# Window attention: queries placed by transfers, masked probabilities moved off VectorE

## The diff under test

The image is loaded as it lies in memory, in whole rows; two rows are loaded again below it, and GpSimd copies two columns per row so that the shifted windows can be read with a fixed stride. The query weights are laid out so that each head's high and low parts fill 16 partitions of their own; VectorE then makes one query tile (`q_s`, all 128 partitions), and eight transfers per step on SyncE's queue write each head's 16 partitions into its place of `qx`, whose other places were zeroed once. The masked probabilities are made by ScalarE (high part) and GpSimd (low part), each in two instructions. GpSimd's steps are unrolled, and the order of the stages is changed.

```diff
+        def load_rows(eng, b, slot, name, lo, hi, at):
             for half in range(2):
...
+                eng.dma_start(img[C * half:C * half + C, slot, at * WD:(at + hi - lo) * WD],
+                              x[b, :, lo:hi, :].rearrange("c y x -> c (y x)")).then_inc(S[name], 16)
...
+        def place_queries(eng, g):
+            eng.wait_ge(S["q_lo"], g + 1)
+            if g >= 2:
+                eng.wait_ge(S["s_done"], g - 1)
+            else:
+                eng.wait_ge(S["zeroed"], 2)
+            for h in range(NH):
+                rows = slice(h * QROWS, (h + 1) * QROWS)
+                eng.dma_start(qx[g % 2][rows, h * WIN:(h + 1) * WIN, :].rearrange("p j w -> p (j w)"),
+                              q_s[rows, :, :].rearrange("p j w -> p (j w)")).then_inc(S["qx_placed"], 16)
...
+            for g in range(AB):
+                place_queries(sp, g)
+                if g == 0:
+                    sp.wait_ge(S["xs_lo"], 2 * 2)
+                    load_image(sp, 1)
+                if g % ABB == ABB - 1 and 2 <= g // ABB + 2 < B:
+                    sp.wait_ge(S["xs_lo"], 2 * (g + 1))
+                    load_image(sp, g // ABB + 2)
...
+            def wrap_columns(n, slot, last):
...
+                nc.gpsimd.tensor_copy(strip[:, 0:ny, :], body[:, WS // 2:last, 0:2]).then_inc(S["strip"], 1)
+                pool.wait_ge(S["strip"], 2 * n + 1)
+                nc.gpsimd.tensor_copy(after[:, WS // 2:last, 0:2], strip[:, 0:ny, :]).then_inc(S["strip"], 1)
...
+            def pair_low(g, u):
+                pool.wait_ge(S["pt_lo"], g + 1)
+                if past(g, 2):
+                    pool.wait_ge(S["o_done"], g - 1)
+                for w in range(2):
+                    nc.gpsimd.tensor_scalar(px_part(u % 2, 1, w), by_window(pt_l), pair_m[:, w:w + 1], None,
+                                            ALU.mult).then_inc(S["px_lo"], 1)
+            attn_steps([(low_part, 5), (pair_low, 5), (normalise, 4), (shift, 3), (k_low, 2), (take_tokens, 0)], None)
-            attn_steps([(low_part, 5), (normalise, 4), (shift, 3), (k_low, 2), (take_tokens, 0)], pool.Fori)
...
-            def spread(g, u):          # ScalarE
-                for h in range(ACT_HEADS):
-                    ins = nc.scalar.activation(qx[u % 2][:, :, h, :], q3, ACT.Copy, scale=head_m[:, h:h + 1])
...
+            def pair_high(g, u):
+                act.wait_ge(S["pt_hi"], g + 1)
+                if past(g, 2):
+                    act.wait_ge(S["o_done"], g - 1)
+                for w in range(2):
+                    nc.scalar.activation(px_part(u % 2, 0, w), by_window(pt_h), ACT.Copy,
+                                         scale=pair_m[:, w:w + 1]).then_inc(S["px_hi"], 1)
...
-            attn_steps([(p_high, 5), (q_high, 2), (k_high, 2), (v_high, 5), (spread, 2), (o_high, 6), (exp, 3)], act.Fori)
+            attn_steps([(q_high, 2), (k_high, 2), (p_high, 5), (pair_high, 5), (v_high, 5), (o_high, 6), (exp, 3)], act.Fori)
...
             def q_low(g, u):           # VectorE
                 dve.wait_ge(S["q_hi"], g + 1)
-                nc.vector.scalar_tensor_tensor(q_s[C:P, :], ps_q[C:P], bias_q[C:P, :], q_s[C:P, :], ALU.add,
+                if past(g, 1):
+                    dve.wait_ge(S["qx_placed"], g * (NH * 16))
+                nc.vector.scalar_tensor_tensor(q_s[:, :, :].rearrange("p j w -> p w j"), ps_q.rearrange("p (w j) -> p w j", j=WIN),
+                                               bias_q[:, :], q_m[:, :].rearrange("p (w j) -> p w j", j=WIN), ALU.add,
                                                ALU.subtract).then_inc(S["q_lo"], 1)
-            def spread(g, u):
-                for h in range(ACT_HEADS, NH):
-                    ins = nc.vector.tensor_scalar(qx[u % 2][:, :, h, :], q3, head_m[:, h:h + 1], None, ALU.mult)
-            def pairs(g, u):
-                for w in range(2):
-                    ins = nc.vector.tensor_scalar(px[u % 2][:, :, :, :, w, :].rearrange("p l n a q -> p (l n a) q"),
-                                                  pt[:, :, :].rearrange("p l (n q) -> p (l n) q", q=WIN),
-                                                  pair_m[:, w:w + 1], None, ALU.mult)
-            attn_steps([(sums, 4), (scores, 3), (reciprocals, 4), (q_low, 2), (maxima, 3), (pairs, 5),
-                        (replicate, 4), (spread, 2), (turn, 4), (v_low, 5), (o_low, 6)], dve.Fori)
+            attn_steps([(q_low, 2), (sums, 4), (reciprocals, 4), (replicate, 4), (scores, 3), (maxima, 3),
+                        (turn, 4), (v_low, 5), (o_low, 6)], dve.Fori)
...
             def s(g, u):               # TensorE
-                pe.wait_ge(S["qx_dve"], g + 1)
-                pe.wait_ge(S["qx_act"], g + 1)
+                pe.wait_ge(S["qx_placed"], g * (NH * 16) + NH * 16)
...
-                    q = qx[u % 2][:, w, :, :].rearrange("p h q -> p (h q)")
+                    q = qx[u % 2][:, :, w]
```

More of the change, by code:

```diff
@@ L38 @@
 MASKED = -1e30
+IMG_SLOT = (HT + 3) * WD
 TINY = float(np.finfo(np.float32).tiny)
@@ L57, in swin_linattn_moe @@
         wst = sb("first_consts", [P, first.shape[1]])
-        _, _, _, w2_f, _, bias_q, bias_k, head_m, pair_m, bias_v, b2_bc = \
-            places(wst, [P, P, C, C, E, 1, 1, NH, 2, P, C])
+        _, _, _, w2_f, _, bias_q, bias_k, low_rows, bias_q_low, pair_m, bias_v, b2_bc = \
+            places(wst, [P, P, C, C, E, 1, 1, 1, 1, 2, P, C])
         wpk_h = sb("weights_h", [P, 3 * P + E], F16)
@@ L78, in swin_linattn_moe @@
         one_rows = sb("one_rows", [P, P], F16)
-        img = sb("img", [P, 2 * HT, WD])
+        img = sb("img", [P, 2, IMG_SLOT])
+        strip = sb("strip", [P, HT, 2])
         xs = [sb(f"xs{i}", [P, AT], F16) for i in range(4)]
@@ L83, in swin_linattn_moe @@
         k_h, k_l = sb("k_h", [P, AT], F16), sb("k_l", [P, AT], F16)
-        q_s = sb("q_s", [P, AT], F16)
+        q_s, q_m = sb("q_s", [P, WIN, NW], F16), sb("q_m", [P, AT], F16)
         spread_buf = sb("spread_buf", [P, 4, NW * P], F16)
-        qx = [spread_buf[:, i, :].rearrange("p (w h q) -> p w h q", h=NH, q=WIN) for i in range(2)]
+        qx = [spread_buf[:, i, :].rearrange("p (j w) -> p j w", w=NW) for i in range(2)]
         sc = [sb(f"sc{i}", [P, AT]) for i in range(2)]
@@ L89, in swin_linattn_moe, with px_part, by_window @@
         prt = sb("prt", [P, AT])
-        pt = sb("pt", [P, 2, AT], F16)
-        pt_h, pt_l = pt[:, 0, :], pt[:, 1, :]
+        pt_h, pt_l = sb("pt_h", [P, AT], F16), sb("pt_l", [P, AT], F16)
         px = [sb(f"px{i}", [P, 2, NP, 2, 2, WIN], F16) for i in range(2)]
+        def px_part(u, part, w):
+            return px[u][:, part, :, :, w, :].rearrange("p n a q -> p (n a) q")
+        def by_window(buf):
+            return buf[:, :].rearrange("p (n q) -> p n q", q=WIN)
         vx = [spread_buf[:, 2 + i, :].rearrange("p (n a c) -> p n a c", a=2, c=P) for i in range(2)]
@@ L133, in swin_linattn_moe @@
         flat = img[:, :, :].rearrange("p a b -> p (a b)")
+        FB1 = HT * WD
         w1_f = flat[:, 0:E * HID]
         f2_f = flat[:, E * HID:E * HID + E * NM * C]
-        fb1_f = flat[C:P, HT * WD:HT * WD + E * HID]
-        fb2_f = flat[:, HT * WD + E * HID:HT * WD + E * HID + E * C]
+        fb1_f = flat[C:P, FB1:FB1 + E * HID]
+        fb2_f = flat[:, FB1 + E * HID:FB1 + E * HID + E * C]
         ps = ctx.enter_context(nc.psum_tensor("ps", [P, 8 * 512], F32))
@@ L153, in swin_linattn_moe @@
         ps_y, ps_gate = bank(7)[:, 0:NT * C], bank(6)[:, NT * C:NT * C + NT * E]
-        ACT_HEADS = 5
         def ps_t1(u):
@@ L180, in o_dst @@
             return buf[:, bass.ds(g * AT + ip * AT // 2, AT // 2)].rearrange("p (a j b) -> p j a b", a=WS, b=WS)
-        names = ("consts tables late vx_zero img_top img w_hi split xs_ready xs_lo xrep_ready k_hi k_lo q_hi q_lo qx_dve qx_act "
+        names = ("consts tables late zeroed img_top img0 img1 strip w_hi split xs_ready xs_lo xrep_ready k_hi k_lo q_hi q_lo qx_placed "
                  "qk_done v_done s_done o_done v_hi v_lo sc_ready max_ready shift_ready exp_ready sum_ready rec_ready "
-                 "norm_ready pt_ready pt_hi pt_lo px_ready o_hi o_lo sbias zeros "
+                 "norm_ready pt_ready pt_hi pt_lo px_hi px_lo o_hi o_lo sbias zeros "
                  "h_done h_ready lstats lmean lveps lrstd lnorm lhi llo t_done t_copied g_done "
@@ L193, in swin_linattn_moe @@
         block = ctx.enter_context(nc.Block())
-        TOP = 4 * WS
-        def load_rows(eng, b, name, pieces):
-            s = WS // 2
+        TOP = 4 * WS + WS // 2
+        QROWS = P // NH
+        def load_rows(eng, b, slot, name, lo, hi, at):
             for half in range(2):
[L202 to L206, removed]
-        def load_image(eng, b):
[L209 to L215, removed]
+                eng.dma_start(img[C * half:C * half + C, slot, at * WD:(at + hi - lo) * WD],
+                              x[b, :, lo:hi, :].rearrange("c y x -> c (y x)")).then_inc(S[name], 16)
```

(94 more changed lines are left out.)

## The program it belongs to

```python
qkv = xt @ w1.T + b1
qkv = jnp.roll(qkv.reshape(b, ht, wd, c, 3), (-ws // 2, -ws // 2), axis=(1, 2))
# ... into windows of 16 tokens: Q, K, V of shape (b, heads, rows, columns, 16, 8)
wei = jnp.einsum('bhijpe,bhijqe->bhijpq', Q, K) / scale + bias      # bias: position and shift masks
attn = jax.nn.softmax(wei, axis=-1)
out = jnp.einsum('bhijpq,bhijqe->bhijpe', attn, V)
```

## Where the time went without the edit

| what | before |
|---|---|
| time, median of 3 | 762.32 us |
| span of the profiled execution | 760.5 us |
| busy over the span: TensorE, VectorE, ScalarE, GpSimd | 582.8, 698.6, 554.2, 559.7 us |
| chain that ended last, by engine | VectorE 35%, GpSimd 24%, issue 21%, TensorE 9%, ScalarE 6% |
| packets under 512 bytes, of all | 71129 of 72008 |
| first conversion of the third step's tokens starts | 21.16 us |
| issue of one transfer on SyncE's queue (the identity matrix) | 0.43 us |
| a store of 128 KB, from issue to landing | 1.9 us |
| GpSimd's passes in one step, from 151.75 us on | 1.03, 0.95, 1.09, 1.18, 0.81 (two conversions), 1.19 (two low parts) us |

### Profiler output for the unedited kernel

The page is one execution under the profiler, slowest core; times in us unless marked ns, Lnnn a source line. Parts: engine busy times, 40 slices in busy tenths (PEclk is TensorE's granted clock), DMA queues, the critical chain, the costliest instruction groups (busy, mean ns, idle before and its releaser), DMA issues.

```text
span 760.5 us, 30045 instructions
## 1 busy us (share of the span) xinstructions
PE 582.8 (77%) x10894; PEld 438.2 (58%) x10894; DVE 698.6 (92%) x1925; ACT 554.2 (73%) x1228; POOL 559.7 (74%) x768
## 2 busy tenths in 40 slices
PE   2566666666666556764599999999999999999995
PEld 1355555555555555663366666666666666666664
DVE  4799999999999989996499999999999999999994
ACT  3788888888888754541278887888788878887884
POOL 5766666666666426665178888888888888888887
PEclk9966766656666565555599999999999999999999
DMA  8945009000001300000000000000000000000000
GB/s 118 106 46 46 2 0 84 0 0 0 0 0 44 84 2 1 0 1 0 1 3 16 11 7 11 10 7 7 14 7 7 7 14 7 7 7 14 8 10 12
DMA packets 72008, 13.69 MB, mean 18 GB/s; under 512 B 71129, under 2 KB 71130, under 8 KB 71770
## 3 DMA queue, kind: packets, MB, share of 16 engines
q1 hardware_dynamic: 71962, 13.05, 12.4%
HBM read 9.84 MB, written 3.21 MB: 17 GB/s over the span
## 4 chain that ended last, share of the span: by engine, by line
DVE 35%; POOL 24%; issue 21%; PE 9%; ACT 6%; SPq 2%; POOLq 1%; DVEq 1%; DMA 0%; ACTq 0%
POOL yc L481 11%; POOL acc L487 9%; DVE xrep L655 5%; DVE px L708 4%; DVE ln_n L304 4%; DVE spread_buf L685 3%; DVE o_l L698 2%; DVE hl L857 2%; SPq L205 2%; DVE spread_buf L661 2%; DVE smax L280 2%; POOL xt L314 2%; DVE ssum L666 2%; PE ps L901 2%; ACT hh L604 2%
## 5 line engine op out<-in xcount | busy, mean ns | idle before, releaser
L857 DVE SCALAR_TENSOR_TENSOR hl<-ps,hh 128x512 f16<-128x512 f32 (+1 forms) x400 | 259.3, 668 | 6.0 <-ACT hh L604 2.7
L604 ACT ACTIVATE hh<-ps 128x512 f16<-128x512 f32 (+1 forms) x400 | 232.8, 587 | 37.8 <-PE ps L1042 37.4
L1057 PE MATMUL ps<-f_h,hh 128*128 128x64 f16 x1600 | 181.9, 193 | 18.4 <-DVE hl L857 18.3
L1057 PEld LDWEIGHTS ps<-f_h,hh 128*128 128x128 f16 x1600 | 147.4, 98 | 76.5 <-DVE hl L857 39.1
L1059 PE MATMUL ps<-f_h,hl 128*128 128x64 f16 x1600 | 182.0, 193 | 0.0
L1058 PE MATMUL ps<-f_l,hh 128*128 128x64 f16 x1600 | 181.9, 193 | 0.0
L1058 PEld LDWEIGHTS ps<-f_l,hh 128*128 128x128 f16 x1600 | 143.9, 98 | 19.7
L481 POOL TENSOR_TENSOR yc<-ye,comb 128x256 f32<-128x256 f32 (+1 forms) x200 | 130.3, 652 | 29.0 <-ACT ye L612 11.1
L1041 PE MATMUL ps<-xa,w_h 128*128 128x512 f16 (+1 forms) x400 | 151.0, 377 | 0.0
L1042 PE MATMUL ps<-xb,w_l 128*128 128x512 f16 (+1 forms) x400 | 150.4, 376 | 0.0
L1059 PEld LDWEIGHTS ps<-f_h,hl 128*128 128x128 f16 x1600 | 144.2, 98 | 0.0
(11 more groups left out here) (147 smaller groups left out, 1616.4 us busy)
## 6 DMA issues: line engine op xcount, KB each, us to landing
img<-in_x SPq DMA_DIRECT2D x6, 729.0 KB, 7.6
out_dram<-acc SPq DMA_DIRECT2D x24, 128.0 KB, 1.9
img<-in_x SPq DMA_DIRECT2D x2, 513.0 KB, 7.0
img<-in_f SPq DMA_DIRECT2D x1, 1024.0 KB, 4.9
img<-in_f SPq DMA_DIRECT2D x1, 512.0 KB, 6.8
img<-in_fb SPq DMA_DIRECT2D x1, 512.0 KB, 8.5
img<-in_x SPq DMA_DIRECT2D x2, 216.0 KB, 4.2
img<-in_x SPq DMA_DIRECT2D x14, 27.0 KB, 6.3
```

Of the source, the lines that this page charges most:

```text
L604: nc.scalar.activation(hh[e % 2][:, m, 0:n], z_src(e, m, n), ACT.Relu).then_inc(S["h_hi"], 1)
L857: nc.vector.scalar_tensor_tensor(hl[e % 2][:, m, 0:n], z_src(e, m, n), 0.0, hh[e % 2][:, m, 0:n], ALU.max, ALU.subtract).then_inc(S["h_lo" ...
L1057: nc.tensor.matmul(dst, hi, f2_h[:, f * NM + m, :], start=False, stop=False, skip_group_check=True)
```

## Measured

Slower: a run takes 13.3% more time than it did.

The kernel takes 863.76 us (863.49 to 864.74, 4 runs) against 762.07 us before, measured beside it: a ratio of 1.133, interval 1.132 to 1.135. It is 101.7 us slower.

What follows compares the result with a forecast made beforehand. The prediction took GpSimd to bound the attention steps at 8.45 us instead of VectorE's 9.19, saving 21 us over 28 steps, with image-load gains and charges cancelling: 762 - 20 = 742 us, 8 in 10 between 727 and 763.

Steps and rivals of the forecast that it cites:

- GpSimd as the limit, at 8.45 us a step: Attention steps: GpSimd replaces VectorE as limit, 8.0 to 8.2 us plus 0.3 us gaps, against 9.19; 21 us go over 28 steps.
- Two masked passes on GpSimd, estimated at 0.85 to 1.0 us each: GpSimd's attention step: two added 448-column masked passes, priced from a subtraction and a conversion, 1.7 to 2.0 us together.
- The pass on VectorE that makes the query tile: VectorE's query subtraction in each attention step: grows from 64 to 128 partitions at the same 448 columns, priced at nothing.
- Placement of the queries by eight transfers, 5.5 us, inside a step: Query transfers: 0.43 us an issue and about 2 us to land, fitting because the scores use them a step later.
- the one way to a slower kernel that the forecast named: Placement outlasting a step holds TensorE's scores: a 9.6 us step gives about 774 us; slower by over 0.2% had chance 0.15.
- Contiguous loads, to start the third step some 3 us sooner: Image loads: contiguous loading starts the second pair of steps some 3 us sooner, cancelled by the charge for later loads.
- The forecast charged each image load 1 to 2 us: Placement queue: each of three later image loads stands ahead of a placement, costing 1 to 2 us each.
- VectorE lost what was said: VectorE's attention step: loses two masked multiplies (1.57 us) and three query spreads (0.92 us), about 9.0 to 6.5 us.
- ScalarE is busy 5.9 us for 5.5: ScalarE's attention step: loses five spreads of 655 ns, gains two passes of that size, 7.3 down to about 5.5 us.

## Afterwards

### Why the prediction was wrong

**The main cause.** The forecast was 742 us (727 to 763), faster; the kernel takes 863.8 us. The changed kernel's attention step, 12.4 us against 9.0 before, is one circle of dependences through the fixed orders of three engines (keys and probabilities are kept as a high and a low f16 part): the keys' low part on GpSimd, the scores on TensorE, the key passes and then the probabilities' high part on ScalarE, then on GpSimd the probabilities' low part, two masked passes and the softmax's multiplication (the normalisation) and subtraction (the shift), all ahead of the next key low part. Putting the probabilities ahead of the key passes on ScalarE, and nothing else, took the kernel from 863.8 to 802.8 us. That is 61 of the 102 us. It took the order and the lengths together: the same late order of ScalarE's passes, put into the kernel before, cost 0.3% (763.9 against 761.9 us), and there the circle's links add up to about 7.6 us, with scores of 1.5 us and no masked passes on GpSimd, under VectorE's step of 9.2 us.

**GpSimd as the limit, at 8.45 us a step.** This is the step that failed. The forecast added up each engine's passes and took the largest sum as the step. GpSimd's passes did become the largest sum (8.9 us busy in the step from 206.49 to 219.13 us), but the engine idled 3.6 us more in each step behind ScalarE. The new stage orders stood in the diff and were not followed from engine to engine.

**Two masked passes on GpSimd, estimated at 0.85 to 1.0 us each.** They take 1.40 us each. Per step that is 2.8 us instead of 1.7 to 2.0, and 2.75 us of it stands in the circle. The estimate from a subtraction of the same width and a conversion of half the width did not hold for a masked pass.

**What was not priced.** Two lengths stood at nothing in the forecast. The queries now lie with 28 elements (56 bytes) between the columns that TensorE loads as weights. A weight load rose from 101 to 167 ns on average, and the scores of a step from about 1.5 to 3.6 us. The clock is not the reason: in two stretches at the same granted clock of 0.50 (1.2 GHz), 150.15 to 151.60 us before and 206.65 to 210.10 us after, the loads of one step took 104 and 162 ns at the median. With half the score matmuls left out, the kernel took 818.0 us, 46 us less, so nearly all of this length counts. The pass on VectorE that makes the query tile, whose growth was priced at nothing, rose from 0.69 to 2.34 us: twice the partitions, and f16 written 56 bytes apart. The Trainium skill, SBUF — State Buffer, section "Door 1: The DMA port swizzle", says in its note on cachelines that one can step for free through 8 elements of bf16, a type as wide as the f16 here. Both lengths (101 to 167 ns, 0.69 to 2.34 us, at a step of 28) agree in direction; no run here changes the step alone.

**Placement of the queries by eight transfers, 5.5 us, inside a step.** From the first of the eight issues to the last landing it takes 6.1 us in the changed kernel (209.74 to 215.85 us), with the 2.3 us of the query tile before that; an issue came every 0.63 us, not every 0.43. This still fits: the queries land 3.4 us before the scores start, and leaving out half of the transfers gave 859.6 us, 4 us less. So the one way to a slower kernel that the forecast named, a step held by the placement, was not the main cause. But it is the next one: with the probabilities put first on ScalarE, leaving out half of the transfers as well took the kernel from 802.8 to 778.5 us. What then remains, 16.7 us above the kernel before, fits a step of 9.42 us against 8.99 (27 x 0.43 = 11.6 us), with GpSimd 89% busy, and a first normalisation 5.1 us later.

**Contiguous loads, to start the third step some 3 us sooner.** They do: its first conversion of the tokens starts at 16.95 us instead of 21.16 us. It bought nothing, since the first normalisation on GpSimd came 8.1 us later (36.26 against 28.12 us): in the first 60 us the scores waited 10.6 us, in three waits, for queries to land, and GpSimd 8.5 us at once for the maxima behind them. The forecast charged each image load 1 to 2 us in the same queue. The load that stood ahead of the second placement held the queue from 21.10 to 23.61 us, before the queries were ready at 24.7; but their landing, beside that load, took 4.1 us where the first and the third placement's took 1.8. So some 2.3 of the 8 us go with an image load; no run tried it apart.

**What held.** VectorE lost what was said: its two masked multiplies and three spreads are gone, and its busy time fell from 98% to 57% of the stretch. In the step from 206.49 us it is busy 7.3 us for 6.5 forecast (the query tile is 1.65 us longer, the copy of the tokens 0.8 us shorter); ScalarE is busy 5.9 us for 5.5. Neither was the limit any longer, so none of it showed in the time.

### What to carry to other kernels

When work moves between engines that run fixed orders, the sum of each engine's passes is only a lower bound for the step. Follow one buffer around: who waits for whom, through what stands ahead in each order, until the circle closes, add its links, and divide by the steps that it spans; an order that was free under a busy engine can become the limit when a link grows. And where the chain of waits shows a stretch of "issue" right behind a transfer's landing, look for another semaphore that the same instruction waits for before blaming the transfer.

### What the runs showed of the hardware

VectorE's copy of the tokens into four places (128 x 1792 f16) took 1380 ns on average before and 628 ns after, the same instruction. Before, GpSimd's key low part was at work when it started, and took 1.18 us where it took 1.03 after. After, GpSimd idled when the copy started, and the probabilities' low part that began 0.18 us later took 1.35 us, for 1.05 in the run with the probabilities first on ScalarE. In that run, from 100 to 250 us, the copy took up to 1.10 us where it started beside a pass of GpSimd; where it kept its 0.63 us while the masked passes ran, these took up to 3.24 us instead of 2.79, and a normalisation that started behind the copy took 1.31 us instead of 0.95. So each slows the other. The Trainium skill, SBUF — State Buffer, section "Who interferes with whom", says that VectorE and GpSimd share one port pair, and that a copy on VectorE can hold it while GpSimd is blocked, or the other way round; the traces agree in that each loses time beside the other.

A GpSimd multiply of 128 x 448 f16 by a 0/1 column took 1404 ns, where its multiply of two f32 operands of the same width took 948 ns.
